# An adjacency-streaming graph kernel: rows in 1 MB transfers through a 5 MB ring, the last panel in seven pieces

**Profiler page.** The page is one execution under the profiler, slowest core; times in us unless marked ns, Lnnn a source line. Parts: engine busy times, 40 slices in busy tenths (PEclk is TensorE's granted clock), DMA queues, the critical chain, the costliest instruction groups (busy, mean ns, idle before and its releaser), DMA issues.

```text
span 846.4 us, 3158 instructions; the slowest of 8 cores (836.1 to 846.4 us)
## 1 busy us (share of the span) xinstructions
PE 363.0 (43%) x612; PEld 156.2 (18%) x612; DVE 273.3 (32%) x200; ACT 256.2 (30%) x302; POOL 191.1 (23%) x137
## 2 busy tenths in 40 slices
PE   0205353544334343525243444334352524369875
PEld 0102121211111111112111211111110201134354
DVE  0033232333333333323233333333332323343345
ACT  0033232323333333323232333333332323253344
POOL 0992212121212121121212121212121121230001
PEclk9857658565867775667668565857667675669988
DMA  8999999999999999999999999999999999999992
GB/s 276 337 336 342 335 339 340 338 342 332 344 339 341 341 340 334 338 335 339 340 342 332 340 337 344 335 334 341 339 337 341 327 334 341 331 340 340 339 297 80
DMA packets 25940, 278.48 MB, mean 329 GB/s; under 512 B 2880, under 2 KB 3008, under 8 KB 11328
## 3 DMA queue, kind: packets, MB, share of 16 engines
q1 hardware_dynamic: 25488, 277.49, 97.2%
q10 hardware_dynamic: 432, 0.79, 0.3%
HBM read 277.22 MB, written 1.05 MB: 329 GB/s over the span
## 4 chain that ended last, share of the span: by engine, by line
DMA 87%; DVE 8%; SPq 3%; issue 1%; PE 1%; ACT 0%; POOL 0%; DVEq 0%; ACTq 0%; POOLq 0%
DMA row_ring<-rows 87%; DVE sums L330 8%; SPq L195 2%; SPq L208 1%; PE ps L436 1%; SPq L200 0%; POOL rstd L271 0%; DVEq L329 0%; ACT res L316 0%; POOL dis L239 0%; ACT tail_y L295 0%; ACT row_ring L285 0%; DVE res L383 0%; SPq L207 0%; DVE stats L352 0%
## 5 line engine op out<-in xcount | busy, mean ns | idle before, releaser
L393 PE MATMUL ps<-col_ring 128*128 128x512 f32 x424 | 305.4, 887 | 445.6 <-ACT col_ring L295 445.6
L330 DVE TENSOR_REDUCE sums<-row_ring 128x1 f32<-128x2048 f32 (+2 forms) x115 | 256.4, 2230 | 527.6 <-DMA row_ring<-rows 527.6
L285 ACT ACTIVATE row_ring<-row_ring 128x2048 f32<-128x2048 f32 (+2 forms) x115 | 214.6, 1866 | 530.5 <-DMA row_ring<-rows 530.3
L235 POOL TENSOR_TENSOR col_sum<-col_sum,col_ring 128x1024 f32<-128x1024 f32 x56 | 131.1, 2340 | 537.5 <-DMA col_ring<-far_colx 536.3
L393 PEld LDWEIGHTS ps<-col_ring 128*128 128x128 f32 x424 | 119.1, 295 | 630.9 <-issue 630.9
L239 POOL TENSOR_TENSOR dis<-deg,minus_half 128x1 f32<-128x1 f32 x56 | 30.7, 549 | 85.0 <-DVE deg L336 85.0
L393 PE MATMUL ps<-own 128*128 128x512 f32 x64 | 27.6, 592 | 0.0
L295 ACT ACTIVATE col_ring<-col_ring,dis 128x256 f32<-128x256 f32 x53 | 26.1, 493 | 4.0 <-POOL dis L239 4.0
L285 ACT ACTIVATION_READ_ACCUMULATOR row_ring<-row_ring 128x1 f32 x115 | 21.4, 186 | 0.0
L403 PE MATMUL ps<-wt_sb,xt_sb 128*128 128x256 f32 x12 | 5.4, 644 | 25.7 <-DMA xt_sb<-tail_xt 25.7
L285 ACT ACT_TABLE_LOAD x1 | 1.3, 1283 | 46.3 <-DMA row_ring<-rows 46.3
(11 more groups left out here) (29 smaller groups left out, 40.2 us busy)
## 6 DMA issues: line engine op xcount, KB each, us to landing
row_ring<-rows SPq DMA_DIRECT2D x111, 2048.0 KB, 26.4
col_ring<-far_colx SPq DMA_DIRECT2D x53, 640.0 KB, 27.9
own<-own_colx SPq DMA_DIRECT2D x2, 2560.0 KB, 16.3
col_ring<-far_colx SPq DMA_DIRECT2D x3, 512.0 KB, 27.1
row_ring<-rows SPq DMA_DIRECT2D x1, 1024.0 KB, 16.6
out<-res SPq DMA_DIRECT2D x4, 256.0 KB, 2.1
row_ring<-rows SPq DMA_DIRECT2D x1, 512.0 KB, 12.6
row_ring<-rows SPq DMA_DIRECT2D x2, 256.0 KB, 5.4
```

The source lines that it names most:

```text
L235: pool.tensor_tensor(col_sum[:, :], col_sum[:, :], col(j), ALU.add).then_inc(col_sum_done, 1)
L285: act.activation(part, part, ACT.Copy, accum_out=sums[:, j, 1 + 2 * c:2 + 2 * c])\
L330: dve.tensor_reduce(sums[:, j, 2 + 2 * c:3 + 2 * c], row_ring[:, n % SLOTS, width // 2:width], AX_X, ALU.add).then_inc(dve_summed, 1)
L393: ins = pe.matmul(h_ps(h, i), x[:, h * P:(h + 1) * P], columns[:, i * BANK:(i + 1) * BANK], start=first, stop=last)
```

**Starting point.**

| what | value |
|---|---|
| time, median of 3 runs | 842.94 us (842.81 to 843.86) |
| span of the profiled execution, slowest core | 846.4 us |
| spans of the 8 cores in it | 836.1 to 846.4 us |
| HBM read over the span | 277.22 MB, 329 GB/s with the writes |
| mean DMA engine busy | 97.2% for the SyncE queue |
| PE, DVE, ACT, POOL busy | 43%, 32%, 30%, 23% |
| chain that ended last | DMA `row_ring<-rows` 87%, DVE sums 8% |
| 2 MB row transfer, issue to landing, median | 26.4 us, 111 of them |

**Task.**

```python
# x: (8192, 256)  adj: (8192, 8192)  W: (256, 256)  b: (256,)   all float32; adj is not symmetric
deg = adj.sum(axis=1)
dis = (deg + 1e-8) ** (-0.5)
a_norm = dis[:, None] * adj * dis[None, :]
x = layernorm(x + (a_norm @ x) @ W.T + b)      # over the last axis, eps 1e-5
```

**Modification.**

`CHUNK` is a row transfer's width in floats per partition: 2048 (1 MB) in place of 4096 (2 MB). The ring is one run of 10240 floats per partition (5 MB) in place of four slots of 4096 (8 MB). The last panel comes in pieces of 2048, 2048, 1024, 1024, 1024, 512 and 512 floats in place of 4096, 2048, 1024, 512 and 512. A transfer waits only until the earlier ones that its window of 10240 floats cannot hold have been summed, so that the seven pieces of the last panel (8192 floats) fit in it together; up to 16 may be under way. The read of `h_t` stays behind the second transfer of its panel, which is now the middle of the panel. The host lays `rows` out in blocks of the new width. Two hunks that only resize `sums` and the semaphores are left out.

```diff
@@ -40,12 +40,11 @@
 DEG_EPS = 1e-8
 NORM_EPS = 1e-5
 
-CHUNKS = 2
-CHUNK = N // CHUNKS
-
-
-LAST_WIDTHS = (CHUNK, CHUNK // 2, CHUNK // 4, CHUNK // 8, CHUNK // 8)
-SLOTS = 4
+CHUNK = 2048
+CHUNKS = N // CHUNK
+LAST_WIDTHS = (2048, 2048, 1024, 1024, 1024, 512, 512)
+RING = 10240
+IN_FLIGHT = 16
 LEAD = 8
 COL_SLOTS = LEAD + 4
 COLX = OWN_ROWS + D
...
@@ -60,17 +59,48 @@
 ACT_PANELS = [t for t in range(OWN) if t not in DVE_PANELS]
 
 
+def widths_of(j):
+
+    return LAST_WIDTHS if j == FAR - 1 else (CHUNK,) * CHUNKS
+
+
+def window_of(j):
+
+    return RING
+
+
+def row_plan():
+
+    plan, at = [], 0
+    for j in range(FAR):
+        column = 0
+        for width in widths_of(j):
+            plan.append((j, column, width, at % RING))
+            column, at = column + width, at + width
+    return plan
+
+
+PLAN = row_plan()
+
+
 def chunks_of(j):
 
-    widths = LAST_WIDTHS if j == FAR - 1 else (CHUNK,) * CHUNKS
-    starts = [sum(widths[:c]) for c in range(len(widths))]
-    return [(j * CHUNKS + c, start // CHUNK, slice(start % CHUNK, start % CHUNK + width))
-            for c, (start, width) in enumerate(zip(starts, widths))]
+    return [n for n in range(len(PLAN)) if PLAN[n][0] == j]
 
 
 def chunks_until(j):
 
-    return chunks_of(j)[-1][0] + 1
+    return chunks_of(j)[-1] + 1
+
+
+def chunks_free_before(n):
+
+    window, first = window_of(PLAN[n][0]), n
+    held = PLAN[n][2]
+    while first > 0 and held + PLAN[first - 1][2] <= window and n - first + 2 <= IN_FLIGHT:
+        first -= 1
+        held += PLAN[first][2]
+    return first
 
 
 def build_program():
...
@@ -92,7 +122,7 @@
         def sem(name):
             return ctx.enter_context(nc.semaphore(name))
 
-        row_ring = sb("row_ring", [P, SLOTS, CHUNK])
+        row_ring = sb("row_ring", [P, RING])
         col_ring = sb("col_ring", [P, COL_SLOTS, COLX])
         own = sb("own", [P, OWN, COLX])
         col_sum = sb("col_sum", [P, OWN_ROWS])
...
@@ -177,7 +207,7 @@
 
         def rows_landed(n):
 
-            return rows_in[n % SLOTS], 16 * (n // SLOTS + 1)
+            return rows_in[n % IN_FLIGHT], 16 * (n // IN_FLIGHT + 1)
 
         def col_landed(j):
             return cols_in[j % COL_SLOTS], 16 * (j // COL_SLOTS + 1)
...
@@ -201,12 +231,15 @@
             for j in range(LEAD):
                 load_col(j)
             for j in range(FAR):
-                for n, half, columns in chunks_of(j):
-                    if n >= SLOTS:
-                        sp.wait_ge(act_summed, n - SLOTS + 1)
-                        sp.wait_ge(dve_summed, n - SLOTS + 1)
-                    sp.dma_start(row_ring[:, n % SLOTS, 0:columns.stop - columns.start], rows[j, half, :, columns])\
-                        .then_inc(rows_in[n % SLOTS], 16)
+                for n in chunks_of(j):
+                    _, column, width, at = PLAN[n]
+                    freed = chunks_free_before(n)
+                    if freed > 0:
+                        sp.wait_ge(act_summed, freed)
+                        sp.wait_ge(dve_summed, freed)
+                    part = column % CHUNK
+                    sp.dma_start(row_ring[:, at:at + width], rows[j, column // CHUNK, :, part:part + width])\
+                        .then_inc(rows_in[n % IN_FLIGHT], 16)
                 if j + LEAD < FAR:
                     load_col(j + LEAD)
             for g in range(GROUPS):
...
@@ -279,8 +312,9 @@
             act.dma_start(xt_sb[:, :, :, :], tail_xt).then_inc(consts_in, 16)
 
             def sum_chunk(j, c):
-                n, _, columns = chunks_of(j)[c]
-                part = row_ring[:, n % SLOTS, 0:(columns.stop - columns.start) // 2]
+                n = chunks_of(j)[c]
+                _, _, width, at = PLAN[n]
+                part = row_ring[:, at:at + width // 2]
                 act.wait_ge(*rows_landed(n))
                 act.activation(part, part, ACT.Copy, accum_out=sums[:, j, 1 + 2 * c:2 + 2 * c])\
                     .then_inc(act_summed, 1)
...
@@ -307,7 +341,7 @@
                         scale(j - 1)
                     if c == 0 and j == OWN_AT:
                         scale_own()
-                    if j == H_AT and c == CHUNKS - 1:
+                    if j == H_AT and c == 1:
                         act.wait_ge(h_done, H_BANKS)
                         act.activation(h_t[:, 0, :].rearrange("p (i n) -> p i n", n=BANK), h_ps_half(0), ACT.Copy).then_inc(h_read[0], 1)
             scale(FAR - 1)
...
@@ -324,10 +358,10 @@
             dve.tensor_copy(tail_y[:, :, :], xw_ps).then_inc(xw_read, 1)
 
             def sum_chunk(j, c):
-                n, _, columns = chunks_of(j)[c]
-                width = columns.stop - columns.start
+                n = chunks_of(j)[c]
+                _, _, width, at = PLAN[n]
                 dve.wait_ge(*rows_landed(n))
-                dve.tensor_reduce(sums[:, j, 2 + 2 * c:3 + 2 * c], row_ring[:, n % SLOTS, width // 2:width],
+                dve.tensor_reduce(sums[:, j, 2 + 2 * c:3 + 2 * c], row_ring[:, at + width // 2:at + width],
                                   AX_X, ALU.add).then_inc(dve_summed, 1)
 
             def degree(j):
...
```

More of the change, by code:

```diff
@@ L104, in build_program @@
         tail_y = sb("tail_y", [P, TAIL, D])
-        sums = sb("sums", [P, FAR, 1 + 2 * len(LAST_WIDTHS)])
+        sums = sb("sums", [P, FAR, 1 + 2 * max(len(widths_of(j)) for j in range(FAR))])
         deg = sb("deg", [P, OWN + FAR])
@@ L134, in build_program @@
         own_in = [sem(f"own_in{i}") for i in range(OWN_LOADS)]
-        rows_in = [sem(f"rows_in{s}") for s in range(SLOTS)]
+        rows_in = [sem(f"rows_in{s}") for s in range(IN_FLIGHT)]
         cols_in = [sem(f"cols_in{s}") for s in range(COL_SLOTS)]
```

**Effect.** The edit hardly moved the run time (+0.28%).

The changed kernel takes 846.41 us (median of 16 runs, 844.42 to 847.45) and the kernel before, timed 16 times beside it, 843.55 us (841.54 to 845.88). The ratio is 1.0028, with a 95% interval of 1.0018 to 1.0039: slower by about 2.9 us, where 5 us less had been forecast.

The account below looks back on a forecast made before the run. The kernel was taken to be bound by its own DMA stream, 337 GB/s with all 16 engines busy. From 842.9 us, less 5.7 us at the stream's end, plus 0.8 us for shorter runs and smaller ring: 838.0 us, range 832 to 846.

Parts of the forecast that it names:

- The price of shorter runs and a smaller ring: Whole stream: 8 KB runs in place of 16 KB and a 5 MB ring could cost rate; charged 0.8 us, unpriced by any row.
- The gain at the end of the stream: Last stages from 815 us: seven pieces in flight keep the stream full; 8.2 us sooner, less 2.5 us, keeps 5.7 us.
- The waiting chain: End of stream: last 256 KB piece issued at 828.97 us behind a 2.30 us sum, landing 3.88 us later.
- PE is ready in time, so the gain gets through: PE's last panel of the main sum: released behind 1 MB, not 2 MB, about 3 us sooner; most gain gets through.
- 11 us "of layer norm and stores": Kernel's end, behind the last panel's work on PE: 11 us of layer norm and stores claimed to stay.
- The way to a slower time: Whole stream: engines drift apart, fast ones run dry in a 5 MB window; rate 1.5% lower, about 849 us; slower 0.20.

Follow-up runs that it names:

- the first comparison: Changed kernel against the kernel before, timed side by side, 16 runs each: 846.41 us against 843.55 us, ratio 1.0028.

**Why the prediction was wrong.**

The forecast was 838.0 us, about 5 us faster; measured were 846.41 us against 843.55 us before, 2.9 us slower.

The main cause of the slowdown is the length of the contiguous run that a row transfer brings to each partition. It was 16 KB in a 2 MB transfer and is 8 KB in a 1 MB one. On chip B, one of the two that the experiments ran on, with 2 MB transfers, an 8 MB ring and seven last pieces, the run (and the layout of the rows in memory with it) was changed from 16 to 8 KB: the mean rate fell from 341.3 to 338.7 GB/s with all DMA engines busy in both, and the time rose from 841.17 to 845.71 us. A smaller cause is TensorE (PE), which does its last product at the lower clock after idling: 8 extra products that kept it busy took 0.9 us off the time and 1.3 us off the span of an average core.

- **The price of shorter runs and a smaller ring.** The forecast charged 0.8 us for both. The first was mis-sized: in the profiles of the first comparison the rate fell from 339.85 to 338.78 GB/s, which puts the time at which the stream would end at its own rate 2.9 us later (823.7 against 820.8 us); in the pair on chip B it moved by 6.4 us. The whole stream pays for it, 224 MB of rows, and with a DMA share of 1.00, all 16 engines busy, nothing hides it. The second cost nothing that the traces show: with the 8 MB ring put back alone the rate stayed at 339 GB/s and the last landing came no earlier (827.3 us, and 826.5 us with 5 MB on the same chip).
- **Behind it, the packets.** In the packet records of the changed kernel a packet of 2, 4 or 8 KB takes 84, 159 or 309 ns (medians), which fits 9 ns and 75 ns for each 2 KB. A packet of 16 KB took 611 ns in the fastest quarter of them in the kernel before, where two of 8 KB need 618 ns. Under load the mean of an 8 KB packet in the bulk is 383.1 ns, so two take 766.2 ns, and a 16 KB packet took 763.8 ns before and 760.0 ns with 2 MB transfers and seven last pieces on chip B. The Trainium skill, page "DMA: Bandwidth & Descriptors", section "Why small descriptors are slow (HBM only)", describes a fixed overhead per packet, with packets of 256 B as its example. The packet times agree that there is a fixed part, an estimated 9 ns here. From 618 against 611 ns, 8 KB runs would cost an estimated 1%; the rate fell by 0.3% in the first comparison and 0.8% on chip B. So the fixed part is large enough, but that it is the reason is argued and not shown.
- **The gain at the end of the stream.** The forecast laid the fade in the rate at the end to small pieces that wait for the sum of a transfer four back, took 8.2 us as the loss, set 2.5 us of it aside for engines that end unevenly, and kept 5.7 us as the gain. This is the step that failed by most: in the profiles the end became more even by 2.2 us. The waiting chain was real on the core that ended last in the profile of before (2.30 us of sum and 3.88 us of transfer), but behind it stood the unevenness. With seven pieces in flight, 16 KB runs and everything issued about 18 us before the last landing, the stream still ended 5.8 us later than its rate allowed, on average over the cores, with the last part of the last piece 5.7 us behind the median one; the kernel before lost 6.5 us in all. Taken alone the seven pieces did not make the kernel faster (ratio 1.0008, 0.9996 to 1.0019, on one chip). The changed kernel loses 4.3 us there. That step goes with the 8 KB runs (5.8 us with 16 KB, 3.8 us with 8 KB, one execution each on chip B, the last pieces the same), not with the pieces. Why shorter runs end more evenly was not tested.
- **PE is ready in time, so the gain gets through.** This was the forecast's next step, with PE about 3 us earlier. PE was indeed earlier: over the eight cores its last panel of the main sum began at 796.4 us on average and not at 800.7 us. But the forecast missed what an idle PE does. The product of the last panel but one now runs behind the first 1 MB of the last panel, and then PE waits 3.3 to 7.1 us for the last degree. On one core its granted clock was 1.00 while it worked, 0.88 over the 5.4 us in which it idled and 0.57 over the last product, most of which so ran at 1.2 GHz, and on the eight cores its last product, 16 entries of matmuls, takes 5.1 to 6.5 us in place of the 3.69 us they took on six of eight cores. It stands on the path that sets the end. The forecast also held fixed 11 us "of layer norm and stores". On the core it read these run from the start of the last product (835.26 us) to the end (846.4 us), so 5.38 us of them were that product, which is the part that changed. With 8 extra products to keep PE busy (chip C) the last one took 3.7 us on all cores, the part behind the last landing fell from 14.2 to 12.7 us, and the time from 845.74 to 844.80 us. The Trainium skill, page "TensorE: Matmul & The Clock Gate", section "Part 1: The HAM clock gate (the "warmup" mystery)", says that throttled is the default state and that activity lifts it. The traces agree: 6.65 us for the last product after 6.26 us of idling, 3.69 us on the same core with the extra products.
- **The way to a slower time.** In the forecast, named as the strongest was that the fast DMA engines would run dry in a 5 MB window. They did not: the DMA share was 1.00 from 40 to 780 us with either ring. The result was slower through the shorter runs, which the forecast had mentioned and hardly priced.

The sum by the first two traces is 2.9 us more by rate, 2.2 us less by a more even end, 1.6 us more behind the last landing: 2.3 us slower on an average core. The time, which is that of the slowest core, moved by 2.9 us; the remaining 0.6 us was not assigned. Where the spans of all timed runs are listed for both kernels, on chip C, the average core moved by 3.5 us (838.8 to 842.3 us) and the time by 2.0 us, as the cores ended closer together. So the 2.3 us may be too low: they rest on one execution of the kernel before, longer than any timed one, in which cores 0 and 1 streamed at 338 GB/s and the other six at 340 to 341.

Nor was it tested why the shorter runs cost more on chip B (4.5 us between two variants) than the whole change did in the first comparison and on chip C (ratio 1.0028 in both). With 8 KB runs the rate was much the same everywhere, 338.3 to 339.1 GB/s; with 16 KB runs it was 339.85 GB/s in the first comparison and 341.34 GB/s on chip B.

**What to carry to other kernels.**

In a kernel whose DMA engines are busy all the time, price everything that shortens the contiguous run of a transfer over the whole stream: 0.3% of rate cost 2.9 us here, more than the 2.2 us that came from a more even end. Before counting on a faster end, ask what ends last when everything is already issued; a fade of the DMA share behind the last issue was unevenness of the engines here, and issuing the last piece 18 us ahead did not remove it. When data comes in finer pieces, look at the engine that consumes them last: with its earlier work done sooner it idles, and here TensorE then did the final piece in 5.1 to 6.5 us, most of it at the lower clock, in place of 3.69 us.

**What the hardware showed unexpectedly.**

With 16 KB runs, 2 MB transfers and everything issued, the DMA share on one core fell to 0.22 and then 0.05, while the bulk showed 1.00 throughout: fifteen of the sixteen parts of the last piece were done by 818.8 us, and one came at 824.1 us. Such a lag was there all along: in the bulk the last part of a transfer landed on average 6.6 us behind its median part. With 8 KB runs in the same transfers this was 4.5 us, the end was 2.0 us more even and the rate 0.8% lower. The ring, at 5 or 8 MB, and the number of transfers for the same runs, 222 or 110 large ones, left the rate at 339 GB/s.
